# A decoder kernel's beginning: loads issued inside the routing, ranks by pairs, first positions from TensorE

### Which function is being tuned?

```
logits = x @ wr                      # 16 heads x 4 nodes per token
top2   = the two best nodes of each head; ties go to the lower index
mix    = softmax over the two chosen logits
pos    = number of earlier tokens of the sequence that belong to the same node
q, k   = rope(x @ wq, pos), rope(x @ wk, pos)   # angles pos * freq, per head and node
out    = for both choices: causal attention among the tokens of that node, times mix
```

### Which lines change?

- The first block issues only `XT` and the first part of the weights; the others are issued by the routing block's queue stream.
- Node ranks start from 3, 2, 1, 0, and three comparisons of shifted slices (six pairs of nodes) are subtracted from one side and added to the other, in place of the 4 x 4 comparisons with a tie mask.
- The positions of heads 0 and 1 no longer come through DRAM: GpSimd builds a 0/1 matrix `spread`, and TensorE multiplies it with the position rows into the still unused `scores` banks. Positions of later heads are loaded as before.
- The first four key chunks go to `projected`, `out_ps`, `turned` and `projected` again, in place of one bank.
- ScalarE's order ahead of step 0 changes, and so does the order of the three stores.
- A later sublayer (layer 2) uses shared semaphores in place of its own; that part is left out below.

```diff
--- before.py
+++ after.py
@@ -623,14 +623,12 @@
 def l0_attn_route(k, W, values, member, absent, chosen, mix, before, ident16):
 
     nc = k.nc
-    pairs = [P, T * H0, NODES, NODES]
     with ExitStack() as ctx:
         sb = lambda name, shape, dt=F32: k.sb("l0r_" + name, shape, dt, ctx)
         logits_ps = k.ps("l0r_logits_ps", [P, T * H0, NODES], ctx)
         values_ps = k.ps("l0r_values_ps", [P, T, KV0, D0], ctx)
         logits = sb("logits", [P, T * H0, NODES])
-        greater = sb("greater", [P, T * H0, NODES, NODES])
-        tied = sb("tied", [P, T * H0, NODES, NODES])
+        first = [sb(f"first{d}", [P, T * H0, NODES - d]) for d in range(1, NODES)]
         rank = sb("rank", [P, T * H0, NODES])
         top, second = sb("top", [P, T * H0]), sb("second", [P, T * H0])
         exps = sb("exps", [P, T * H0, NODES])
@@ -647,6 +645,10 @@
                     mm = nc.tensor.matmul(values_ps[:, t], k.XT[:, t * P:(t + 1) * P], W("wv"), start=True, stop=True)
                 mm.then_inc(values_ready.sem, 1)
 
+            @block.sync
+            def _(sp):
+                k.load_rest(sp)
+
             @block.gpsimd
             def _(g):
                 nc.gpsimd.memset(before[:, 1, :], 1.0)
@@ -669,21 +671,22 @@
             @block.vector
             def _(v):
                 link = k.vchain
+                for n in range(NODES):
+                    last = nc.vector.memset(rank[:, :, n:n + 1], float(NODES - 1 - n))
+                link(v, last)
                 v.wait_ge(logits_ready.sem, logits_ready.base + 1)
                 link(v, nc.vector.tensor_copy(logits[:], logits_ps[:]))
                 link(v, nc.vector.tensor_reduce(top[:], logits[:], AX.X, ALU.max))
                 nc.vector.tensor_tensor(exps[:], logits[:], bc(top[:].unsqueeze(2), [P, T * H0, NODES]),
                                         ALU.subtract).then_inc(shifted.sem, 1)
 
-                one = bc(logits[:].unsqueeze(3), pairs)
-                other = bc(logits[:].unsqueeze(2), pairs)
-                link(v, nc.vector.tensor_tensor(tied[:], other, one, ALU.is_equal))
-                nc.vector.tensor_tensor(greater[:], other, one, ALU.is_gt)
-                flat = "p a n m -> p a (n m)"
-                link(v, nc.vector.tensor_tensor(tied[:].rearrange(flat), tied[:].rearrange(flat),
-                                                bc(W("earlier").unsqueeze(1), [P, T * H0, NODES * NODES]), ALU.mult))
-                link(v, nc.vector.tensor_tensor(greater[:], greater[:], tied[:], ALU.add))
-                link(v, nc.vector.tensor_reduce(rank[:], greater[:], AX.X, ALU.add))
+                for d in range(1, NODES):
+                    last = nc.vector.tensor_tensor(first[d - 1][:], logits[:, :, 0:NODES - d], logits[:, :, d:], ALU.is_ge)
+                link(v, last)
+                for d in range(1, NODES):
+                    link(v, nc.vector.tensor_tensor(rank[:, :, 0:NODES - d], rank[:, :, 0:NODES - d], first[d - 1][:],
+                                                    ALU.subtract))
+                    link(v, nc.vector.tensor_tensor(rank[:, :, d:], rank[:, :, d:], first[d - 1][:], ALU.add))
                 ranks = bc(rank[:].rearrange("p (t h) n -> p t (h n)", t=T).unsqueeze(2), [P, T, 2, ROWS0])
                 nc.vector.tensor_scalar(member[:], ranks, 1.5, None, ALU.is_lt)
                 nc.vector.tensor_scalar(chosen[:, 0], ranks, 0.5, None, ALU.is_lt)
@@ -781,6 +784,7 @@
         chosen_dram = nc.dram_tensor("l0h_chosen_dram", (CHOICES, ROWS0, N), BF16, kind="Internal").ap()
         wq = sb("wq", [P, 2, 4 * D0])
         pos = sb("pos", [P, N], BF16)
+        spread = sb("spread", [ROWS0, 2, NODES, FREQS], BF16)
         chosen = sb("chosen", [P, 2, CHOICES, N], BF16)
         key_masks = sb("key_masks", [NODES, 2, N], BF16)
         query_picks = sb("query_picks", [NODES, 2, CHOICES, N], BF16)
@@ -794,11 +798,12 @@
         (wq_loaded_0, wq_loaded_1, routes_stored, pos_loaded, chosen_loaded_0, chosen_loaded_1,
          masks_loaded_0, masks_loaded_1, turns_ready, turns_reduced, turns_folded, trig_ready, projected_ready,
          k_copied, q_taken, q_turned, q_rotated, k_rotated, slots_ready, scores_ready, topped, exp_ready,
-         combined, turned_ready, turned_copied, out_ready, out_copied) = k.sems(
+         combined, turned_ready, turned_copied, out_ready, out_copied, spread_set,
+         positions_spread) = k.sems(
             "l0h", "wq_loaded_0 wq_loaded_1 routes_stored pos_loaded chosen_loaded_0 "
             "chosen_loaded_1 masks_loaded_0 masks_loaded_1 turns_ready turns_reduced turns_folded trig_ready "
             "projected_ready k_copied q_taken q_turned q_rotated k_rotated slots_ready scores_ready topped exp_ready "
-            "combined turned_ready turned_copied out_ready out_copied")
+            "combined turned_ready turned_copied out_ready out_copied spread_set positions_spread")
         chosen_loaded, wq_loaded = (chosen_loaded_0, chosen_loaded_1), (wq_loaded_0, wq_loaded_1)
         masks_loaded = (masks_loaded_0, masks_loaded_1)
         both = [P, 2, S]
@@ -807,6 +812,7 @@
         chosen_of = lambda s: bc(chosen[:, step(s)[0] % 2, :, of_batch(s)].unsqueeze(2), [P, CHOICES, 2, S])
         unit = lambda x, s, i: x[:, s % 2, KEYS[i][0]:KEYS[i][0] + CHOICES * KEYS[i][1]]\
             .rearrange("p (o w) -> p o w", o=CHOICES)
+        k_place = lambda chunk: {1: out_ps[:].rearrange("p a s -> p (a s)"), 2: turned[:]}.get(chunk, projected[:])
         inverse = lambda s: scores[:, s % 2, CHOICES * P:CHOICES * P + TB * CHOICES].rearrange("p (i o) -> p i o", i=TB)
         with nc.Block() as block:
 
@@ -818,7 +824,7 @@
                     sp.dma_start(wq[:, h % 2], k.dram["l0_wq"][h]).then_inc(wq_loaded[h % 2], 16)
 
                 def load_positions(h):
-                    if h >= 1:
+                    if h >= 3:
                         sp.wait_ge(turns_ready, h)
                     for n in range(NODES):
                         row = pos_dram[h * NODES + n:h * NODES + n + 1]
@@ -841,16 +847,14 @@
                                  chosen_dram[:, h * NODES:(h + 1) * NODES].rearrange("o r s -> r o s"))\
                         .then_inc(masks_loaded[h % 2], 16)
 
-                sp.dma_start(pos_dram, pos_t[0:ROWS0, :]).then_inc(routes_stored, 16)
                 sp.dma_start(chosen_dram.rearrange("o r s -> r o s"), chosen_t[0:ROWS0]).then_inc(routes_stored, 16)
                 sp.dma_start(absent_dram, absent_t[0:ROWS0, :]).then_inc(routes_stored, 16)
+                sp.dma_start(pos_dram, pos_t[0:ROWS0, :]).then_inc(routes_stored, 16)
                 load_weights(0)
                 load_weights(1)
                 sp.wait_ge(routes_stored, 48)
-                load_positions(0)
                 load_chosen(0)
                 load_masks(0)
-                load_positions(1)
                 load_chosen(1)
                 load_masks(1)
                 for h in range(2, H0):
@@ -874,7 +878,9 @@
 
                 def project_k(chunk):
                     g, (part, half) = chunk // 4, K_CHUNKS[chunk % 4]
-                    out = free_place(("k", chunk))
+                    if chunk == 3:
+                        pe.wait_ge(k_copied, 1)
+                    out = free_place(("k", chunk)) if chunk >= 4 else k_place(chunk)
                     w = W("wk")[:, (2 * g + part) * P:(2 * g + part + 1) * P]
                     nc.tensor.matmul(out, w, k.XT[:, half * BANK:(half + 1) * BANK], start=True, stop=True)\
                         .then_inc(projected_ready, 1)
@@ -933,11 +939,20 @@
                                      probs_t[:, s % 2, S:S + P], start=False, stop=True, skip_group_check=True)\
                         .then_inc(out_ready, 1)
 
+                pe.wait_ge(spread_set, 2)
+                for h in range(2):
+                    for half in range(2):
+                        mm = nc.tensor.matmul(scores[:, h, half * BANK:(half + 1) * BANK],
+                                              spread[:, h].rearrange("r n f -> r (n f)"),
+                                              pos_t[0:ROWS0, half * BANK:(half + 1) * BANK], start=True, stop=True)
+                    mm.then_inc(positions_spread, 1)
                 pe.wait_ge(k.loaded_projections, 16)
                 for chunk in range(4):
                     project_k(chunk)
                 for s in range(AHEAD):
                     project_q(s)
+                pe.wait_ge(turns_ready, 2)
+                pe.wait_ge(k_copied, 4)
                 score(0)
                 for s in range(STEPS):
                     if s + 1 < STEPS:
@@ -962,15 +977,17 @@
                     if g >= 1:
                         act.wait_ge(k_rotated, G0 * B * g - 2 + 2 * half)
                     nc.scalar.activation(k_both[:, part, half * BANK:(half + 1) * BANK],
-                                         projected[:], ACT.Copy, scale=D0 ** -0.5)\
```

(59 more changed lines are left out.)

### What does the profiler show before the change?

The page is one execution under the profiler, slowest core; times in us unless marked ns, Lnnn a source line. Parts: engine busy times, 40 slices in busy tenths (PEclk is TensorE's granted clock), DMA queues, the critical chain, the costliest instruction groups (busy, mean ns, idle before and its releaser), DMA issues. The chain is left out here.

```text
span 1985.0 us, 23801 instructions
## 1 busy us (share of the span) xinstructions
PE 1402.2 (71%) x8374; PEld 1058.3 (53%) x8374; DVE 1202.4 (61%) x2327; ACT 695.9 (35%) x1421; POOL 439.8 (22%) x451
## 2 busy tenths in 40 slices
PE   2688888888775995854727938677259747964795
PEld 2466666666644663732617926556237625832573
DVE  4599999999455675135686465343467367436744
ACT  1366566656222562321311220032024233423341
POOL 0366665655112001021002210000010041004000
PEclk8699999998877897876968959589679876977697
DMA  5101111010010101600004400000200000000000
GB/s 179 49 27 38 39 34 38 27 39 15 1 55 0 33 1 32 195 15 0 1 12 147 133 0 1 1 0 1 85 0 1 1 0 1 1 0 0 0 1 11
DMA packets 31413, 60.36 MB, mean 30 GB/s; under 512 B 6720, under 2 KB 17984, under 8 KB 31040
## 3 DMA queue, kind: packets, MB, share of 16 engines
q1 hardware_dynamic: 30272, 56.62, 8.9%
q0 software_dynamic: 1024, 2.23, 0.5%
HBM read 54.65 MB, written 4.18 MB: 30 GB/s over the span
## 5 line engine op out<-in xcount | busy, mean ns | idle before, releaser
L187 POOL TENSOR_TENSOR rstd<-spread,minus_half 128x4 f32<-128x4 f32 x36 | 36.8, 1024 | 961.6 <-DVE spread L169 961.6
L911 PE MATMUL l0h_scores<-l0h_k_rot,l0h_q_slots 128*128 128x128 f32 (+1 forms) x1024 | 205.8, 348 | 0.0
L911 PEld LDWEIGHTS l0h_scores<-l0h_k_rot,l0h_q_slots 128*128 128x128 f32 x1024 | 168.7, 206 | 13.1
L1115 POOL TENSOR_TENSOR l0h_k_part<-large_weights,l0h_sines 128x512 f32<-128x512 f32 x64 | 83.1, 1298 | 219.5 <-PE l0h_scores L911 126.3
L991 ACT ACTIVATE l0h_scores<-l0h_scores,l0h_top 128x128 f32<-128x128 f32 (+1 forms) x256 | 100.6, 393 | 27.8 <-DVE l0h_top L1068 27.6
L887 PE MATMUL l0h_projected<-XT,l0h_wq 128*128 128x256 f32 x256 | 71.0, 401 | 18.3 <-DVE l0h_q_rot L1055 9.2
L1062 DVE TENSOR_TENSOR l0h_q_slots<-l0h_q_rot,l0h_chosen 128x1024 f32<-128x1024 f32 x64 | 78.4, 1225 | 7.0 <-DVE l0h_q_rot L1059 0.5
L1116 POOL TENSOR_TENSOR l0h_k_rot<-large_weights,l0h_cosines 128x512 f32<-128x512 f32 x64 | 81.9, 1280 | 0.0
L901 PE MATMUL l0h_scores<-l0h_key_masks,l0h_query_picks 4*128 4x128 bf16 (+1 forms) x256 | 44.6, 255 | 50.6 <-DVE l0h_probs L1085 50.5
L1068 DVE TENSOR_REDUCE l0h_top<-l0h_scores 128x2 f32<-128x256 f32 (+1 forms) x128 | 65.0, 546 | 6.5 <-PE l0h_scores L911 6.5
L1422 ACT ACTIVATE l0n_probs<-l0n_scores,l0n_top 128x256 f32<-128x256 f32 x128 | 53.9, 483 | 38.9 <-DVE l0n_top L1453 38.8
(11 more groups left out here) (708 smaller groups left out, 3674.6 us busy)
## 6 DMA issues: line engine op xcount, KB each, us to landing
l1e_experts<-in_l_experts SPq DMA_DIRECT2D x16, 768.0 KB, 4.4
l0e_experts<-in_l_experts SPq DMA_DIRECT2D x15, 578.0 KB
l0h_chosen<-l0h_chosen_dram SPq DMA_DIRECT2D x64, 128.0 KB, 2.9
l0h_pos<-l0h_pos_dram SPq DMA_DIRECT2D x64, 64.0 KB, 2.0
small_weights<-in_w_l_ffn SPq DMA_DIRECT2D x1, 4016.0 KB, 12.0
large_weights<-in_w_l_xattn SPq DMA_DIRECT2D x1, 2632.0 KB, 9.1
l0h_wq<-in_l_wq SPq DMA_DIRECT2D x16, 128.0 KB, 2.9
large_weights<-in_w_l_attn SPq DMA_DIRECT2D x2, 512.0 KB, 5.5
```

The costliest lines, as they stand in the source:

```text
L911: mm = nc.tensor.matmul(at[:, slot], q_slots[:, s % 2, slot, part, i * P:(i + 1) * P], k_rot[:, s % 2, part, 0:KEYS[i][1]], start=False, s ...
L1115: nc.gpsimd.tensor_tensor(k_part[:], source, at_batch(sines, s), ALU.mult)
```

### What were the times without the change?

| quantity | value |
|---|---|
| time, median of 3 runs | 1983.05 us (1978.85 to 1985.16) |
| the profiled execution's own time | 1986.88 us |
| its span | 1985.0 us |
| busy in the span: TensorE, VectorE, ScalarE, GpSimd | 1402.2, 1202.4, 695.9, 439.8 us |
| mean granted TensorE clock | 0.83 of full speed |

### What was predicted before the run?

The prediction took the kernel ahead of step 0 as one serial chain; gains of 6.8 us (start), 7.8 (ranks) and 12 (heads block), together 26.6, gave 1956.5 us, 1949 to 1966 in 8 cases of 10.

### Faster or slower?

New time over old: 0.9855, so faster.

| kernel | median | lowest to highest |
|---|---|---|
| before | 1982.97 us (4 runs) | 1978.85 to 1985.16 us |
| changed | 1953.58 us (4 runs) | 1951.49 to 1956.44 us |

The ratio is 0.9855, with a 95% interval of 0.9833 to 0.9877: 29.4 us less by the medians. The profiled execution of the changed kernel took 1955.33 us, its span 1953.6 us.

The account below looks back on a forecast made before the run.

Parts of the forecast that it names:

- The start: Ahead of routing: with only two loads in the first block, routing starts near 7.8 us, not 14.62; 6.8 us gained.
- The ranks: VectorE's node ranks: nine short operations, scaled from 0.69 us per 512 elements, take 3.7 us, not 11.5; 7.8 us gained.
- The heads block: Up to the first query rotation: angles at 2 us, head 0 cosines about 10.5, rotation about 14; 12 us gained.
- The shift kept to the end: In the steps: VectorE, busy 47.56 of 50 us, starts from the first rotation, so the earlier start should be kept.
- The way to no gain: Later stages: shifted low-clock stretches add 2% to TensorE's 1402 us busy time, giving 28 us back, about 1985 us.

### Why was the prediction right, and which terms were off?

The cause of the gain. The kernel got 29.4 us faster (1982.97 to 1953.58 us, ratio 0.9855, interval 0.9833 to 0.9877) because the serial work ahead of the first attention step is 28.5 us shorter: the first query rotation starts at 41.09 us in place of 69.56. Three links of that chain make it up, 7.0 us at the loads, 7.3 us in the ranks, 14.2 us in the heads block, and all behind it is shifted. Putting the links back one at a time shows each: with the loads issued in the first block again the rotation came 7.35 us later and the time was 1961.4 us; with the old ranks 8.1 us later and 1960.4 us; with the old heads block 14.0 us later and 1966.4 us. The time lost in each, 7.8, 6.8 and 12.8 us, adds up to 27.4 us against the 29.4 of the whole, in medians that move by about 3 us between the runs of the kernel before (1979.98 to 1982.97 us). By the ratios to the kernel before on the same chip the losses are 9.5, 6.7 and 13.9 us, 30.1 against 28.8. Each ratio is known to about 4 to 5 us, so the times bear out the sum, and the size of each link comes from the timelines.

How near the number came is in part chance. The forecast was 26.6 us and 1956.5 us; the chain gave 28.5, because a start and a heads block that gained more (0.2 and 2.2 us) outweighed ranks that gained less (0.5), and the rest of the 29.4 lies within the scatter of the later stages.

Point by point:

- The start. The prediction let the routing begin near 7.8 us in place of 14.62, 6.8 us gained, as only two loads stand ahead of it. It began at 7.64. The other loads, now beside the routing, cost nothing: the heads block took 12.0 us to its first rotation with them there and with them back in the first block, and from the first matmul to the heads block it was 21.4 and 21.5 us.
- The ranks. The prediction scaled the nine short operations from the 0.69 us of a 512-element one, to 3.7 us in all, a gain of 7.8. They took 4.2 us (13.45 to 17.62 us), a gain of 7.3. The step that is off is the scaling: the operations on 384 elements took 0.56 us, those on 256 0.42 and those on 128 still 0.39. (In plain proportion to the 512-element price the 2304 elements of the nine would come to 3.1 us; how the prediction came to 3.7 it does not say.) The Trainium skill (VectorE: DVE Perf Modes, "The TRN2 errata — SBUF-src ops pay a fixed extra latency per instruction") has a fixed cost per instruction, and for an fp32 `tensor_tensor` (N + 151) cycles at 0.96 GHz, which it found exact at 512 and 2048 elements. The trace agrees at 384 elements (0.56 us; an estimate by that page is 0.557) and 256 (0.42; 0.424), and not at the 128 of the rank slices, where it shows 0.39 us and the estimate is 0.29.
- The heads block. The prediction had the sines and cosines of the first head 10.5 us into the block and the first rotation at about 14, a gain of 12. Measured are 9.8 (the cosines end at 38.89 us) and 12.0, a gain of 14.2. The mechanism was the predicted one: the query projection waited 3.45 us for the key copies behind the sines. The mis-sized term is TensorE's. The prediction names no price for a projection, but the 3.5 us that it leaves between the cosines and the rotation have room for two key copies of 0.6 us and a query projection of 2.08 us, which is what that one takes in the kernel before, at a granted clock of 0.50. In the changed kernel the clock stands at 0.98 from 34 to 40 us, the last two key projections take 1.02 us and the query projection 1.13, so 2.2 us pass between cosines and rotation, 1.3 fewer, of which the query projection makes 0.95. Of the 0.7 us by which the cosines came earlier, 0.3 was there when ScalarE began its first angles (1.7 us into the block, forecast 2); the other 0.4 is not taken apart. With the three banks taken away again and all else kept, the clock stayed at 0.50, the query projection took 2.07 us and the rotation came 17.2 us into the block.
- The shift kept to the end. The prediction said that the steps, with VectorE busy 47.56 of 50 us, keep an earlier start. The 50 us at the same place behind the first rotation show 47.56 again after the change, and the first sublayer's closing product starts 28.2 us earlier (497.5 against 525.7 us).
- The way to no gain, a longer busy time of TensorE in later stages at a lower clock, did not come: TensorE is busy 1400.2 us against 1402.2, at a mean clock of 0.835 against 0.83.

What stays open: in the two profiled executions the lead grows from 28.2 to 31.3 us in the stage with the experts of layer 0, which took 149.4 us before and 146.3 after. That stage took 146.2 us with the old heads block put back, 145.7 with the loads put back, and 148.7 us with the old ranks put back. So it is long in the two traces with the old ranks and 145.7 to 146.5 us in the six with the new ones, but the extra time falls in different parts of the stage, and there is one trace of each kernel. Whether the ranks set it stays open.

Inside the heads block the parts do not add up one by one. Positions spread by TensorE gave 3.9 us when they were the only change there (26.3 to 22.4 us to the rotation), and cost 7.2 us when they alone were taken back (12.0 to 19.3; 0.9 of it is the query projection at the lower clock). With the old order ScalarE went from the positions straight into four copies that alternate with projections on one bank; so the early positions found the first key projection, which now runs behind the spreading matmuls, not ready. The new order on ScalarE gave 5.2 us more (22.4 to 17.2) and the banks another 5.2 (17.2 to 12.0), part of it by the clock.

### What carries over to other kernels?

Work ahead of a long loop at a steady pace was worth nearly its full length here (28.5 us at the loop's start, 28.2 behind it): price it link by link from the timeline, and check with a marker behind the loop (here the first closing product) that the lead is still there. When one engine's wait is taken away, look at what that engine does next: the early positions were worth 3.9 us until the copies behind them were reordered and given banks of their own, and 7.2 us then. And price matmuls at the clock that the new order will get, as a range between both levels; the last two of four back-to-back projections ran in half the time of the same projections taken in turns with a copy.

### What did the runs show of the hardware?

The granted clock of TensorE followed the gaps between the same few matmuls. With gaps of 0.69 and 1.81 us between the key projections it stayed at 0.50 of full speed from 34 to 40 us (the 1.2 GHz level) and a projection took 2.08 us; with the projections back to back it rose to its full level of 2.4 GHz, with 2.07 us for the first of them and 1.02 us for the last two. The Trainium skill (TensorE: Matmul & The Clock Gate, "What's actually happening") says that the throttled state is the default and that activity releases it; the two traces agree. The clock at the start does not explain the difference: with only the ranks put back the spreading matmuls took 1.89 us, as long as with one bank (1.88), and the four projections behind them, back to back, still came down from 2.07 to 1.92, 1.41 and 1.02 us:

```profile
37.33 1.89 PE L946 MATMUL l0h_scores<-l0a_pos_t,l0h_spread 64*128 64x512 bf16 x4 [2.59 <-POOL l0h_spread L1142]
39.14 2.07 PE L886 MATMUL l0h_projected<-XT,large_weights 128*128 128x512 f32 x2
...
43.97 1.02 PE L886 MATMUL l0h_projected<-XT,large_weights 128*128 128x512 f32 x2
```

When the clock rises differs for the same code of this block: here it came later than in the changed kernel, where the spreading matmuls took 1.26 us, and so did the rotation, by 0.9 us in the block. It does not last through a pause either: with the positions through DRAM three projections back to back came down to 1.02 us, and the fourth, behind 7.01 us without a matmul, took 2.08 again.

On VectorE the fp32 `tensor_tensor` operations on slices of the ranks took 0.56, 0.42 and 0.39 us for 384, 256 and 128 elements. The last step is not a floor for 128 elements: a `tensor_tensor` on 128 in the same trace, whose inputs lie side by side and not four apart, took 0.29 us. The comparison on 128, which reads two such slices and writes side by side, took 0.38 us, so the 0.1 us seems to lie in the reading; no run takes it apart further.

```profile
17.20 0.39 DVE L689 TENSOR_TENSOR l0r_rank<-l0r_rank,l0r_first 128x128 f32<-128x128 f32 x1
...
22.99 0.29 DVE L703 TENSOR_TENSOR l0a_mix<-l0r_second,l0r_top 128x128 f32<-128x128 f32 x1
```
